# Counting the edges of a graph by one-hot products on TensorE instead of element scatters

## The chip, the cores and the metric

One NeuronCore of a Trainium2 chip runs the whole program. The metric is the device time of one execution in microseconds. Before the change the median of three runs is 4133.96 us (4128.29 to 4136.92).

## The reference

A graph of 6250 nodes with 128 features and 106,250 directed edges (the same list with source and destination exchanged is in it, and a loop at each node), sorted by destination. Four graph layers follow one another, each added to its input and layer-normalized per node. Cut to what matters:

```
edge_index = stack([src, dst])                       # 106250 edges, N = 6250 nodes
L0: three times  z = h + segment_sum(h[src], dst)    # sum over incoming edges
                 z = relu(batchnorm(z @ W1 + b1)) @ W2 + b2     # then relu(batchnorm) but for the last
L1: agg = segment_sum(x[dst], src) / max(out_degree, 1); relu(agg @ W1.T + b1) @ W2.T + b2
L2: agg = segment_sum(x[src], dst) / max(in_degree, 1);  relu(bn(agg @ Wl.T + bl + x @ Wr.T)) + x
L3: w = edge_weight / segment_sum(edge_weight, dst)[dst]
    neigh  = segment_max(relu(x @ Wp + bp)[src] * w, dst)       # then linear, normalize, relu: h
    neigh2 = segment_sum(h[src] * w, dst) / max(in_degree, 1)
    out = relu(h @ W2_self + neigh2 @ W2_neigh + b2)
```

## The kernel before, in words

The sums over edges are products with a dense 6250 x 6250 matrix: the entry (source, destination) of the counts is the number of edges between the two, small enough to be exact in bf16. Nodes lie in tiles of 125 (`TN`); ten blocks (`NBLK`) of five tiles make 625 destinations (`BLK`). Source node 125 j + p stands on partition p in tile j.

**Build** (up to the end of the first sum). ACT's queue first writes zeros over the ten blocks of `counts` in device memory (`zero_piece`, 8000 KB each). The edges are cut into 104 groups of 8 x 128. For each group SP's queue loads a row of neighbours' keys over 128 partitions (`keys_in`), VectorE compares each edge's key with those near it (L1024) and so gets the count for the first edge of each pair, and POOL writes the counts by eight indirect transfers of 128 single elements (L825). Between these POOL waits for VectorE's slots, for the zeros of the block, and for a plan made at run time (`dve_late_plan`) that keeps it from running ahead of the first sum. When a block has its counts, ACT's queue loads it in ten panels (`load_panel`): five source tiles by 625 destinations, held as 128 partitions of 640 columns each (`CJ`, 6400 bytes a row). TensorE multiplies x, split in three bf16 parts (`xpart`), with the panel (L516), and transposes the panel in tiles of 125 by 125 (L522). ACT copies the transposes out with sums along the rows (L730) and its queue stores them in `turned`, again as 128 partitions. SP's queue meanwhile writes zeros over the first seven of ten blocks of `shares`, the float32 matrix of edge weights (`blank_part`, 1600 KB a part, from 128 partitions), and VectorE works out edge weights between the groups (`dve_share_columns`, L949).

**Four passes** (`pe_dense`, n = 1 to 4). Each goes over the whole matrix in ten chunks (destinations) of ten panels, n = 3 over `turned` and the others over `counts`. SP's queue loads the panels into four buffers (`sp_cast_panels`, L491 and L488), ACT and VectorE cast them to float32r into three slots (L460, L457, L470), TensorE multiplies two float32r halves of the features with each (L594). A buffer is free when its panel has been cast. Between passes come batch norms, linear layers and transposes of rows. In the first pass ACT's queue also writes the zeros of the remaining three blocks of `shares` (`blank_slices`, by `ZEROS_AT`: one slice of 3200 KB a chunk and five at the end), and it waits for these before the next batch norm. POOL scatters the weights into `shares` by 832 indirect transfers of 128 elements (L855) beside the passes.

**Last stage.** The pooled features are stored to `table` (L1536), POOL gathers them per edge (L405), VectorE scans for the maximum, and TensorE sums with panels of `shares` (L1606). The results go to `out` (L1886). Table and out are stored from partitions 0 to 124:

```
sp.dma_start(table[c * BLK:(c + 1) * BLK, :].rearrange("(j p) f -> p j f", p=TN), pool_rows[c % 2])
sp.dma_start(out[d * BLK:(d + 1) * BLK, :].rearrange("(j p) f -> p j f", p=TN), end_rows_of[d])
```

Two rows of degrees go to device memory in the same way, from `rin[0:TN, :]` and `rdeg[0:TN, :]` (`store_degrees`, L641), with 4 bytes to a run. All order is written out by hand with semaphores; each queue takes its transfers in program order.

Of the kernel before, what the change touches and what calls it, by code (L numbers as in the profile page):

```python
# [40 lines left out]
ZBUILT = 7  # L41
ZEROS_AT = {"dense1": (1,) * 10, "taken1": 5, "dense2": (0,) * 10}
# [13 lines left out]
def build_program(nc, a, out):  # L56
# [3 lines left out]
    with ctx:  # L60
# [9 lines left out]
        key_rows = nc.dram_tensor("key_rows", [G, KRW], F32).ap()  # L70
        counts = nc.dram_tensor("counts", [NBLK + 1, CPIECE], BF16).ap()
# [5 lines left out]
        counts_flat = counts.rearrange("c (e o) -> (c e) o", o=1)  # L77
# [4 lines left out]
        def sb_with(name, shape, also, dt=F32R):  # L82
# [5 lines left out]
        X, CX = sb_with("X", ([128, N],), "CX")  # L88
        HH, XH = sb_with("HH", ([128, 6400],), "XH")
# [8 lines left out]
        panel = [PAN[:, :].bitcast(BF16)[:, u * SUBJ * CJ:(u + 1) * SUBJ * CJ].rearrange("p (j d) -> p j d", j=SUBJ)  # L98
                 for u in range(NPAN)]
        turned_panel = [w.rearrange("p j d -> p (j d)")[:, 0:TW] for w in panel]  # L100
        turned_tile = [w.rearrange("p (j d) -> p j d", j=SUBJ) for w in turned_panel]
        stage = [X[:, :].bitcast(BF16)[:, u * TW:(u + 1) * TW].rearrange("p (t k n) -> p t k n", t=TPB, n=TN)
                 for u in range(NTURN)]
        XP2F, CP = sb_with("XP2", ([128, 3200],), "CP")
        XP2 = XP2F[:, :].bitcast(BF16)
        xpart = [HH[:, 0:3200].bitcast(BF16).rearrange("p (j f) -> p j f", f=D),
                 HH[:, 3200:6400].bitcast(BF16).rearrange("p (j f) -> p j f", f=D),
                 XP2.rearrange("p (j f) -> p j f", f=D)]
# [17 lines left out]
        zneed_i = sb("zneed_i", [1, G], I32)  # L126
# [13 lines left out]
        val_slot = [sb(f"val_slot{b}", [128, GT], BF16) for b in range(2)]  # L140
# [6 lines left out]
        pneed_i, limits = plan_row[:, 0:G].bitcast(I32), plan_row[:, G:G + NBLK]  # L147
# [3 lines left out]
        gneed_f, gneed_i = plan_more[:, 0:NBLK], plan_more[:, NBLK:2 * NBLK].bitcast(I32)  # L151
# [30 lines left out]
        least = B[:, 2560 + 4 * T:2560 + 4 * T + G]  # L182
        far = PAN[0:G, 0:GE]
        zneed_f = PAN[0:1, 1024:1024 + G]
        base_f = PAN[0:1, 1280:1280 + G]
        group_no = PAN[0:1, 1536:1536 + G]
        pneed_f = PAN[0:1, 1664:1664 + G]
        due = PAN[0:1, 1792:1792 + NBLK]
        since = PAN[0:1, 2048:2048 + NBLK * G].rearrange("p (g c) -> p g c", c=NBLK)
        beyond = PAN[0:1, 2048:2048 + NBLK * G].rearrange("p (g c) -> p g c", c=NBLK)  # L190
        under = PAN[0:1, 2048:2048 + NBLK * G].rearrange("p (c g) -> p c g", g=G)
        most = B[:, 2560 + 4 * T + G:2560 + 4 * T + 2 * G]
        key_i = DEG[:, 0:T + 2 * GT].bitcast(I32)
        row_h = DEG[0:G, 848:848 + KRW].bitcast(I32)
# [300 lines left out]
        def pe_first_dense(pe):  # L495
# [34 lines left out]
            for b in range(2):  # L530
                chunk(0, b)
# [1761 lines left out]
        def either(eng, usual, general):  # L2293
# [3 lines left out]
            with eng.Else():  # L2297
                general()
# [457 lines left out]
```

## Time and profile before

| | |
|---|---|
| median of 3 runs | 4133.96 us (4128.29 to 4136.92) |
| profiled execution | 4135.47 us, span 4133.5 us |
| PE busy | 3099.5 us (75%) |
| POOL busy | 2481.7 us (60%) |
| DVE busy | 2215.5 us (54%) |
| ACT busy | 1752.1 us (42%) |
| moved by DMA | 1102.74 MB, mean 267 GB/s |
| build, to the last copy of the first sum | 0 to 1272.7 us |
| four passes, to the last matmul | to 2826.0 us |
| last stage | from 2900.3 us |

PE is TensorE, DVE VectorE, POOL GpSimd, SP the engine whose queue issues most transfers (SPq; ACTq is ScalarE's queue). The DMA share is the mean busy share of sixteen DMA engines: 1.0 means that all are at work. KB are 1024 bytes, MB and GB are powers of ten. The clock beside it is the one granted to TensorE, as a share of 2.4 GHz.

### The profile page before, as it was taken

Reading aid. Unit: us, or ns where it says so; the run is one execution under the profiler, and the core shown is the slowest. Engines: PE = TensorE matmul, PEld = TensorE weight load, DVE = VectorE, ACT = ScalarE, POOL = GpSimd, SP = SyncE. Lnnn points to the kernel's source line nnn. Section 1 sums busy time; section 2 is a strip of 40 time slices with the busy share of each in tenths; the row PEclk is TensorE's granted clock in tenths of the full one; section 3 lists DMA queues with packets and bytes.
Section 4 is the critical chain, followed back from the end, with each engine's and each line's share of the span. In section 5 each row is a group of like instructions: output and inputs, shape, how many; then the busy total and the mean of one; then the engine's idle time right before and its main releaser. Section 6 shows DMA issues by size and latency. Waiting matters only on the chain.

```text
span 4133.5 us, 62989 instructions
## 1 busy us (share of the span) xinstructions
PE 3099.5 (75%) x20849; PEld 2706.6 (65%) x20849; DVE 2215.5 (54%) x5844; ACT 1752.1 (42%) x3473; POOL 2481.7 (60%) x2510
## 2 busy tenths in 40 slices
PE   0004887555357799689979999997478989899998
PEld 0003665444346798589969988996467777777776
DVE  6866656666663543478872235444334444444446
ACT  0002555333236455467775546555233333333321
POOL 3677777776744444355465666551777777777740
PEclk9999998777688899899989989998689999999999
DMA  9999999899864899967748855882447767777764
GB/s 367 380 366 368 365 362 339 316 354 357 318 245 156 261 339 325 328 231 269 266 122 292 269 188 191 263 262 84 129 149 240 257 236 270 250 246 256 245 236 175
DMA packets 299608, 1102.74 MB, mean 267 GB/s; under 512 B 95680, under 2 KB 108255, under 8 KB 284112
## 3 DMA queue, kind: packets, MB, share of 16 engines
q1 hardware_dynamic: 154694, 740.02, 50.4%
q10 hardware_dynamic: 64778, 303.80, 19.6%
q0 software_dynamic: 79872, 55.32, 5.6%
q8 instruction: 175, 2.87, 0.3%
q14 instruction: 89, 0.73, 0.0%
HBM read 810.91 MB, written 337.16 MB: 278 GB/s over the span
## 4 chain that ended last, share of the span: by engine, by line
PE 36%; POOL 23%; DMA 18%; issue 10%; DVE 5%; ACT 4%; another core or an unknown queue 1%; ACTq 1%; POOLq 1%; DVEq 0%; SPq 0%
PE PS L594 22%; POOL PAN L405 19%; DMA counts<-SSB 7%; PE PS L516 5%; DMA PAN<-counts 4%; POOL counts L825 4%; DMA BB<-key_rows 3%; PE PS L1606 2%; DMA counts<-val_slot,idx_slot 2%; PE PS L522 2%; PE PS L572 1%; DVE CX L470 1%; ACT CX L460 1%; PE PS L1240 1%
## 5 line engine op out<-in xcount | busy, mean ns | idle before, releaser
L855 POOL DMA_INDIRECT shares<-dst_f,spare x832 | 841.7, 1012 | 771.3 <-DMA shares<-dst_f,spare 545.6
L825 POOL DMA_INDIRECT counts<-val_slot,idx_slot x832 | 812.4, 976 | 379.7 <-issue 281.7
L405 POOL DMA_INDIRECT PAN<-table,src_i x832 | 814.9, 979 | 355.0 <-issue 273.3
L516 PE MATMUL PS<-PAN,HH 125*128 125x375 bf16 x2000 | 361.3, 304 | 640.1 <-DMA PAN<-counts 640.0
L516 PEld LDWEIGHTS PS<-PAN,HH 125*128 125x128 bf16 x2000 | 179.7, 101 | 681.4 <-issue 508.5
L730 ACT ACTIVATE X<-PS 125x625 bf16<-125x625 bf16 x500 | 345.2, 692 | 492.6 <-PE PS L522 429.4
L594 PE MATMUL PS<-CX,XH 125*128 125x376 f32 x2000 | 471.8, 318 | 70.7 <-ACT CX L460 44.0
L594 PE MATMUL PS<-CX,XL 125*128 125x376 f32 x2000 | 464.4, 314 | 0.0
L1692 ACT ACTIVATE BB<-PAN,ew 128x128 f32<-128x128 f32 x832 | 254.2, 388 | 452.1 <-DMA PAN<-table,src_i 452.1
L470 DVE CAST CX<-PAN 125x3125 fp32r<-125x3125 bf16 x80 | 231.3, 2891 | 277.5 <-PE PS L594 233.8
L594 PEld LDWEIGHTS PS<-CX,XH 125*128 125x128 f32 x2000 | 318.3, 197 | 75.0 <-issue 41.6
L594 PEld LDWEIGHTS PS<-CX,XL 125*128 125x128 f32 x2000 | 317.7, 197 | 0.0
L594 PE MATMUL PS<-CP,XH 125*128 125x376 f32 (+1 forms) x1330 | 304.9, 310 | 14.7 <-ACT CP L460 8.9
L1024 DVE SCALAR_TENSOR_TENSOR ST<-BB,spare 128x255 bf16<-128x255 f32 x624 | 262.5, 484 | 80.0 <-DMA BB<-key_rows 69.7
L460 ACT ACTIVATE CX<-PAN 125x3125 fp32r<-125x3125 bf16 x80 | 224.7, 2813 | 190.1 <-PE PS L594 107.9
L594 PE MATMUL PS<-CP,XL 125*128 125x376 f32 (+1 forms) x1330 | 301.4, 308 | 0.0
L1606 PE MATMUL PS<-XP,HH 125*128 125x375 f32 (+1 forms) x1000 | 286.2, 434 | 13.4 <-DVE HH L1798 13.4
L1606 PE MATMUL PS<-PAN,HH 125*128 125x375 f32 (+1 forms) x1000 | 292.0, 441 | 2.4 <-issue 2.4
L949 DVE SCALAR_TENSOR_TENSOR DEG<-DEG 128x127 bf16 (+1 forms) x832 | 267.6, 354 | 9.2
L1785 DVE TENSOR_TENSOR DEG<-DEG,PS 128x375 f32<-128x375 f32 (+1 forms) x180 | 85.6, 479 | 324.6 <-PE PS L1606 324.6
L1758 DVE TENSOR_TENSOR_SCAN BB<-BB,PS 128x1024 f32<-128x1024 f32 x104 | 243.4, 2340 | 15.6 <-PE PS L1574 15.2
L470 DVE CAST CP<-PAN 125x3125 fp32r<-125x3125 bf16 x53 | 158.2, 2985 | 171.9 <-PE PS L594 146.4
(317 smaller groups left out, 6039.5 us busy)
## 6 DMA issues: line engine op xcount, KB each, us to landing
PAN<-counts SPq DMA_DIRECT2D x300, 800.0 KB
shares<-SSB SPq DMA_DIRECT2D x70, 1600.0 KB
counts<-SSB ACTq DMA_DIRECT2D x10, 8000.0 KB, 35.0
PAN<-counts ACTq DMA_DIRECT2D x100, 800.0 KB
XP<-shares SPq DMA_DIRECT2D x50, 1600.0 KB
PAN<-shares SPq DMA_DIRECT2D x50, 1600.0 KB
turned<-X ACTq DMA_DIRECT2D x100, 781.2 KB, 9.0
PAN<-turned SPq DMA_DIRECT2D x100, 781.2 KB
```

Source lines behind the costliest of these rows:

```text
L405: nc.gpsimd.indirect_dma_start(out=gbuf[g % 2][:, k, :], out_offset=None, in_=source, in_offset=bass.IndirectOffsetOnAxis(ap=src_i[:, t:t ...
L460: last = nc.scalar.activation(cast_tile(v), cast_source(v), ACT.Copy)
L470: nc.vector.tensor_copy(cast_tile(v), cast_source(v)).then_inc(cast_dve, 1)
L516: nc.tensor.matmul(dense_ps[b][h], xpart[part][0:TN, s * SUBJ + j, :], panel[u % NPAN][0:TN, j, lo:lo + w], start=(s == 0 and j == 0 and p ...
L594: last = nc.tensor.matmul(wide_ps[b][h][:, 0:w], halves[part][0:TN, s * SUBJ + j, :], cast_tile(v)[:, j, lo:lo + w], start=(s == 0 and j = ...
L730: nc.scalar.activation(stage[u % NTURN][0:TN, t, :, :], turn_ps[m][0:TN, :, 0:TN], ACT.Copy, accum_out=in_sums[:, s, bass.ds(i * (2 * TPB) ...
L825: nc.gpsimd.indirect_dma_start(out=counts_flat, out_offset=bass.IndirectOffsetOnAxis(ap=idx_slot[b][:, k:k + 1], axis=0), in_=val_slot[b][ ...
L855: nc.gpsimd.indirect_dma_start(out=shares_flat, out_offset=bass.IndirectOffsetOnAxis(ap=share_at[:, t:t + 1], axis=0), in_=share[:, t:t + ...
L949: last = nc.vector.scalar_tensor_tensor(out=share_junk[:, k * 128:k * 128 + 2 * HALO + 1], in0=half_key[:, bass.ds(lo, 2 * HALO + 1)], sca ...
L1024: last = nc.vector.scalar_tensor_tensor(out=junk[k], in0=KR[b][:, k * 128:k * 128 + NEAR], scalar=key_e[:, at(k, 1)], in1=mask[:, :], op0= ...
L1606: last = nc.tensor.matmul(part_ps[h], h_rows[0:TN, c * SUBJ + j, :], wpanel[u % NWP][0:TN, j, lo:lo + w], start=(j == 0), stop=(j == SUBJ ...
L1692: last = nc.scalar.activation(weighed[:, k, :], gbuf[g % 2][:, k, :], ACT.Copy, scale=ew[:, g * GT + k:g * GT + k + 1])
```

## The change

The scatters, the zeros of `counts`, the keys and the run-time plan go. Each tile t of 125 destinations is built on the chip: it is split in 25 groups of five neighbouring destinations, and a window of 128 edges is gathered for each (20 indirect loads in all). VectorE makes two one-hot matrices of a window's edges, source place in its tile (125 columns) and source tile times destination of the five (250 columns), and TensorE's product of the two is the count of each (125 x 250). ACT copies these to a tile of counts, 125 partitions by 6250 columns of bf16. TensorE multiplies its 50 sub-tiles with x (three bf16 parts and a column of ones for the degree, 385 columns, with the counts now as stationary operand) and transposes them. VectorE adds the parts; ACT copies the transposes and the first linear layer's result. SP's queue stores the tile of counts and the turned tile, and two zero parts of `shares` after each tile: all ten blocks now (`ZBUILT` 10). The passes' zeros go (`ZEROS_AT`). The panels of the passes become 125 partitions of 3125 columns without padding, and `counts` is laid out by destination tile, so that a panel of counts is read in runs of 625 elements. A graph whose windows do not fit takes the general path as before.

```diff
@@ -27,19 +27,25 @@
...
-ZBUILT = 7
-ZEROS_AT = {"dense1": (1,) * 10, "taken1": 5, "dense2": (0,) * 10}
...
+ZBUILT = 10
+ND = 5
+NTILE = N // TN
...
+HOTW = 256
+HOT_SIZES = (4, 4, 4, 4, 4, 4, 1)
+NHOT = len(HOT_SIZES)
+HOT_AT = {0: 0, 1: 1, 3: 2, 4: 3, 6: 4, 7: 5, 9: 6}
+HOT_RING = 4
+WIN = 128
+ZEROS_AT = {"dense1": (0,) * 10, "taken1": 0, "dense2": (0,) * 10}
...
@@ -67,14 +73,12 @@
...
-        counts = nc.dram_tensor("counts", [NBLK + 1, CPIECE], BF16).ap()
+        counts = nc.dram_tensor("counts", [NTILE, 128, N], BF16).ap()
         turned = nc.dram_tensor("turned", [NBLK, 128, NBLK * TW], BF16).ap()
...
-        panel = [PAN[:, :].bitcast(BF16)[:, u * SUBJ * CJ:(u + 1) * SUBJ * CJ].rearrange("p (j d) -> p j d", j=SUBJ)
-                 for u in range(NPAN)]
...
+        panel = [PAN[:, :].bitcast(BF16)[:, u * SUBJ * CJ:u * SUBJ * CJ + TW] for u in range(NPAN)]
...
+        count_tile = [w.rearrange("p (j d) -> p j d", d=TN) for w in
+                      (BB[0:TN, 0:TW].bitcast(BF16), BB[0:TN, 3200:3200 + TW].bitcast(BF16))]
+        stage = [w.rearrange("p (s f) -> p s f", s=NBLK) for w in
+                 (PAN[0:TN, 0:TW].bitcast(BF16), PAN[0:TN, 3200:3200 + TW].bitcast(BF16))]
...
+        def cast_to(v):
+            return cast_slot(v).rearrange("p (j t f) -> p j t f", j=SUBJ, t=TPB)
+
         def cast_source(v):
             n, u = 1 + v // (NBLK * NSUB), v % (NBLK * NSUB)
-            return (turned_tile if n == 3 else panel)[u % NPAN][0:TN, :, 0:BLK]
+            if n == 3:
+                return panel[u % NPAN][0:TN, :].rearrange("p (j t f) -> p j t f", j=SUBJ, t=TPB)
+            return panel[u % NPAN][0:TN, :].rearrange("p (t j f) -> p j t f", j=SUBJ, t=TPB)
...
                 if n == 3:
-                    sp.dma_start(turned_panel[u % NPAN], turned[c:c + 1, :, s * TW:(s + 1) * TW].rearrange(
-                        "a p f -> (a p) f")).then_inc(panel_in[u % NPAN], 16)
+                    sp.dma_start(panel[u % NPAN][0:TN, :], turned[c, 0:TN, s * TW:(s + 1) * TW]
+                                 ).then_inc(panel_in[u % NPAN], 16)
                 else:
-                    sp.dma_start(panel[u % NPAN].rearrange("p j d -> p (j d)"),
-                                 piece(counts, c)[:, s * SUBJ * CJ:(s + 1) * SUBJ * CJ]
+                    sp.dma_start(panel[u % NPAN][0:TN, :].rearrange("p (t f) -> p t f", t=TPB),
+                                 counts[c * TPB:(c + 1) * TPB, 0:TN, s * BLK:(s + 1) * BLK].rearrange("t p f -> p t f")
                                  ).then_inc(panel_in[u % NPAN], 16)
...
+            def bundle(t, m):
+
+                g = t * NHOT + m
+                ring, to = hot_slot(t, m)
+                pe.wait_ge(hot_ready, g + 1)
+                if g > 1:
+                    pe.wait_ge(hot_kept, g - 1)
+                for k in range(HOT_SIZES[m]):
+                    last = nc.tensor.matmul(to[:, k, 0:ND * NTILE], hot[:, ring, k, 0:TN],
+                                            hot[:, ring, k, 128:128 + ND * NTILE], start=True, stop=True)
+                last.then_inc(hot_full, 1)
+
+            def sums_and_turns(t, s):
+
+                if s == 0:
+                    pe.wait_ge(hot_kept, NHOT * (t + 1))
+                    if t:
+                        pe.wait_ge(agg_kept, t)
+                if t == 0:
+                    pe.wait_ge(xp_ready, s + 1)
+                n = t * NSUB + s
+                if n > 1:
+                    pe.wait_ge(turns_kept, n - 1)
+                for k in range(SUBJ):
+                    j = s * SUBJ + k
+                    nc.tensor.matmul(agg_wide, count_tile[t % 2][:, j, :], x_wide[0:TN, j, :], start=(j == 0),
+                                     stop=False)
+                    last = nc.tensor.transpose(turn_ps[n % 2][0:TN, k, 0:TN], count_tile[t % 2][:, j, :],
+                                               ident_h[0:TN, 0:TN])
+                last.then_inc(turns_full, 1)
+                if s == NSUB - 1:
+                    nc.tensor.matmul(agg_ps3, ident_h[0:TN, 0:TN], x_wide[0:TN, t, 0:3 * D],
+                                     start=False, stop=True).then_inc(agg_made, 1)
...
+            for t in range(NTILE + 4):
+                if t == 2:
+                    for c in range(1, NBLK):
+                        turn_keys(c)
                 for s in range(NSUB):
-                    u = b * NSUB + s
-                    pe.wait_ge(xp_ready, s + 1)
-                    pe.wait_ge(panel_in[u % NPAN], i * (16 * uses) + 16 * (u // NPAN + 1))
-                    for j in range(SUBJ):
-                        for part in range(3):
-                            for h, (lo, w) in enumerate(((0, HALF), (HALF, BLK - HALF))):
-                                nc.tensor.matmul(dense_ps[b][h], xpart[part][0:TN, s * SUBJ + j, :],
-                                                 panel[u % NPAN][0:TN, j, lo:lo + w],
-                                                 start=(s == 0 and j == 0 and part == 0), stop=False)
-                        m = (u * TPB + j) % 2
-                        pe.wait_ge(turn_taken, i * (2 * NSUB * TPB) + (u * TPB + j + 3))
-                        for k in range(SUBJ):
-                            last = nc.tensor.transpose(turn_ps[m][0:TN, k, 0:TN],
-                                                       panel[u % NPAN][0:TN, k, j * TN:(j + 1) * TN],
-                                                       ident_h[0:TN, 0:TN])
-                        last.then_inc(turn_full, 1)
-                    if s == 3 and not (isinstance(i, int) and b == 0):
-                        linear(i if b else i - 1, 1 - b)
-                add_own(dense_ps[b], lambda t: bass.ds(i * (2 * TPB) + (b * TPB + t), 1)).then_inc(dense_full, 1)
-
-            for b in range(2):
-                chunk(0, b)
-            with pe.Fori(1, NBLK // 2) as i:
-                for b in range(2):
-                    chunk(i, b)
-            linear(NBLK // 2 - 1, 1)
-            pe.wait_ge(lin_taken, NBLK + 2)
-
-        def add_own(to, tile):
-
-            for t in range(TPB):
-                h, lo = (0, t * TN) if t < 3 else (1, t * TN - HALF)
-                for part in range(3):
-                    last = nc.tensor.matmul(to[h][:, lo:lo + TN],
-                                            xpart[part][0:TN, tile(t), :].rearrange("p a f -> p (a f)"),
-                                            ident_h[0:TN, 0:TN], start=False, stop=(part == 2 and t in (2, 4)))
-            return last
+                    if t < NTILE and s in HOT_AT:
+                        bundle(t, HOT_AT[s])
+                    if 0 <= t - 1 < NTILE:
+                        sums_and_turns(t - 1, s)
+                    if s == 3 and 0 <= t - 2 < NTILE:
+                        turn_rows(t - 2)
+                    if s == 6 and 0 <= t - 3 < NTILE:
+                        linear(t - 3)
...
+            def keep_bundle(t, m):
+
+                g = t * NHOT + m
+                act.wait_ge(hot_full, g + 1)
+                if m == 0 and t > 1:
+                    act.wait_ge(agg_made, t - 1)
+                    act.wait_ge(tile_out[t % 2], 16 * (t // 2))
+                n, first = HOT_SIZES[m], 4 * m
+                nc.scalar.activation(
+                    count_tile[t % 2].rearrange("p j (k d) -> p k j d", d=ND)[:, first:first + n, :, :],
+                    hot_slot(t, m)[1][:, 0:n, 0:ND * NTILE].rearrange("p k (j d) -> p k j d", d=ND), ACT.Copy
+                ).then_inc(hot_kept, 1)
+
+            def keep_turns(t, s):
+
+                n = t * NSUB + s
+                act.wait_ge(turns_full, n + 1)
+                if s == 0 and t > 1:
+                    act.wait_ge(turned_out[t % 2], 16 * (t // 2))
+                nc.scalar.activation(stage[t % 2][:, s, :].rearrange("p (k n) -> p k n", k=SUBJ),
+                                     turn_ps[n % 2][0:TN, :, 0:TN], ACT.Copy).then_inc(turns_kept, 1)
...
+            def store_tile(t):
+                sp.wait_ge(hot_kept, NHOT * (t + 1))
+                sp.dma_start(counts[t, 0:TN, :], count_tile[t % 2].rearrange("p j d -> p (j d)")
+                             ).then_inc(tile_out[t % 2], 16)
+
+            def store_turned(t):
+                sp.wait_ge(turns_kept, NSUB * (t + 1))
+                sp.dma_start(turned[:, 0:TN, t * BLK:(t + 1) * BLK].rearrange("s p f -> p s f"), stage[t % 2]
+                             ).then_inc(turned_out[t % 2], 16)
...
+            blanks = 0
+            for t in range(NTILE + 1):
+                if t < NTILE:
+                    store_tile(t)
+                if t:
+                    store_turned(t - 1)
+                while blanks < min(10 * ZBUILT, (t + 1) * 10 * ZBUILT // NTILE):
+                    blank_part(*divmod(blanks, 10))
+                    blanks += 1
...
+            def window(k, c):
+                nc.gpsimd.indirect_dma_start(
+                    out=win_to[k][:, c, :], out_offset=None, in_=pairs,
+                    in_offset=bass.IndirectOffsetOnAxis(ap=first_i[0:BPC, k, c:c + 1], axis=0)).then_inc(win_rest[k] if c else win_first[k], 16)
...
+            def bundle(t, m):
+
+                c, at = divmod(t * BPT + 4 * m, BPC)
+                g = t * NHOT + m
+                ring = hot_slot(t, m)[0]
+                if g >= HOT_RING:
+                    dve.wait_ge(hot_full, g - HOT_RING + 1)
+                for k in range(HOT_SIZES[m]):
+                    nc.vector.tensor_scalar(hot[:, ring, k, 0:TN], iota_h[:, 0:TN], p_cols(c)[:, at + k:at + k + 1], None,
+                                            ALU.is_equal)
+                    last = nc.vector.tensor_scalar(hot[:, ring, k, 128:128 + ND * NTILE], iota_h[:, 0:ND * NTILE],
+                                                   q_cols(c)[:, at + k:at + k + 1], None, ALU.is_equal)
+                last.then_inc(hot_ready, 1)
...
+            def keep_rows(t):
+
+                dve.wait_ge(agg_made, t + 1)
+                if t > 1:
+                    dve.wait_ge(agg_turned, t - 1)
+                nc.vector.tensor_copy(rin[0:TN, t:t + 1], agg_wide[:, 3 * D:3 * D + 1])
+                nc.vector.tensor_reduce(out=agg_rows[t % 2], in_=agg_ps3.rearrange("p (q f) -> p f q", q=3), axis=AX.X,
+                                        op=ALU.add).then_inc(agg_kept, 1)
...
+                    if m in ((4, 6) if t % 4 else (1, 4, 6)) and 3 <= t < NTILE and shares_made[0] < T // GT:
+                        part(dve, shares_made[0])
+                        shares_made[0] += 1
```

## Rows read from the trace of the kernel before

**Rows 1.** The page's slices: mean busy share of the DMA engines, in tenths.
```profile
DMA  9999999899864899967748855882447767777764
```
**Rows 2.** Windows of the whole core: PE, PEld, DVE, ACT, POOL, clock, DMA share, GB/s.
```profile
400.00:500.00 100.00, 84.12 (x832) 66.75 (x831) 64.79 (x365) 59.07 (x155) 76.03 (x79) 0.95 1.01 366
...
1500.00:1600.00 100.00, 91.48 (x609) 89.84 (x608) 45.04 (x22) 50.91 (x25) 45.63 (x47) 0.97 0.91 326
...
2200.00:2300.00 100.00, 100.00 (x683) 98.56 (x682) 28.14 (x22) 57.58 (x23) 62.44 (x55) 1.00 0.84 271
```
**Rows 3.** The chain that ended last: start us, us, what.
```profile
1228.57 0.81 PE PS L516 x6
1229.66 0.81 PE PS L516 x6
...
1271.97 0.76 ACT AA L622 x2
...
1684.04 14.14 DMA shares<-blank
...
1726.29 2.01 ACT CX L457 x5
...
2805.69 20.29 PE PS L594 x140
...
2900.30 1.97 POOL PAN L405
```
**Rows 4.** DMA issues of the whole span: queue, count, KB each, us to landing.
```profile
PAN<-counts SPq DMA_DIRECT2D x300, 800.0 KB
shares<-SSB SPq DMA_DIRECT2D x70, 1600.0 KB
...
shares<-blank ACTq DMA_DIRECT2D x15, 3200.0 KB, 15.5
...
out<-BB SPq DMA_DIRECT2D x10, 312.5 KB
```
**Rows 5.** Timeline of SP's queue: start us, us spent issuing.
```profile
1275.08 1.93 SPq L491 DMA_DIRECT2D PAN<-counts  x4
...
4092.06 34.97 SPq L1886 DMA_DIRECT2D out<-BB  x10
```
**Rows 6.** Windows of a burst of panels and of the out stores.
```profile
1277.00:1284.00 7.00, 4.03 (x8) 2.07 (x8) 0.57 (x4) 6.11 (x8) 3.71 (x4) 0.62 1.02 418
...
4098.00:4123.00 25.00, 17.04 (x103) 14.99 (x101) 19.48 (x68) 5.09 (x18) 0.00 (x0) 0.92 0.36 107
```
**Rows 7.** Windows of 1 us during the table stores.
```profile
2888.00:2889.00 1.00, 0.83 (x8) 0.64 (x6) 0.00 (x0) 0.69 (x1) 0.00 (x0) 1.00 0.36 105
...
2892.00:2893.00 1.00, 0.00 (x0) 0.00 (x0) 0.00 (x0) 0.00 (x0) 0.00 (x0) 1.00 0.35 102
```
**Rows 8.** DMA view of 2088 to 2112 us: share in 40 slices; packets, MB, share.
```profile
DMA  2445656996999997949999999954555565320000
...
q10 hardware_dynamic: 6255, 0.03, 28.9%
```
**Rows 9.** DMA view of 100 to 280 us (zeros, keys, scatters).
```profile
DMA packets 21592, 67.15 MB, mean 373 GB/s; under 512 B 4321, under 2 KB 4321, under 8 KB 21589
```
**Rows 10.** Timeline of VectorE, right after the flag is known.
```profile
33.21 0.25 DVE L2519 CAST base_i<-PS 1x104 int32<-1x104 f32 x1 [1.07 <-DVEq L2517]
```
**Rows 11.** Groups of instructions: shapes, count, busy us, mean ns, idle before.
```profile
L730 ACT ACTIVATE X<-PS 125x625 bf16<-125x625 bf16 x500 | 345.2, 692 | 492.6 <-PE PS L522 429.4 <-issue 61.3 <-ACT X L730 0.5
...
L949 DVE SCALAR_TENSOR_TENSOR DEG<-DEG 128x127 bf16 x736 | 240.5, 355 | 9.0
...
L873 DVE SCALAR_TENSOR_TENSOR PAN<-PAN,dst_f 128x832 f32<-128x832 f32 x1 | 1.0, 1026 | 0.0
...
L1842 DVE TENSOR_SCALAR keyloc<-keyloc 128x832 f32<-128x832 f32 x1 | 0.6, 593 | 0.0
...
L910 DVE CAST ident_h<-ident 128x128 bf16<-128x128 f32 x1 | 0.2, 226 | 0.0
...
L855 POOL DMA_INDIRECT shares<-dst_f,spare x832 | 841.7, 1012 | 771.3 <-DMA shares<-dst_f,spare 545.6
```

More of the change, by code:

```diff
@@ new lines, in chosen @@
+            def chosen(c0, c1):
+                n = c1 - c0
+                less = block_q[:, c0:c1, :]
+                limit = thr[:, c0:c1].unsqueeze(2).to_broadcast([BPC, n, WIN])
+                dve.wait_ge(win_rest[0] if c0 else win_first[0], 16 * n)
+                placed_after(dve, nc.vector.tensor_tensor(out=less, in0=win[0][:, c0:c1, :, 0], in1=limit, op=ALU.is_lt))
+                placed_after(dve, nc.vector.tensor_reduce(out=first_f[0:BPC, 2, c0:c1], in_=less, axis=AX.X, op=ALU.add))
+                nc.vector.tensor_tensor(out=first_i[0:BPC, 1, c0:c1], in0=first_f[0:BPC, 1, c0:c1],
+                                        in1=first_f[0:BPC, 2, c0:c1], op=ALU.add).then_inc(first_at, 1)
@@ new lines, in keys @@
+            def keys(c0, c1, temps):
+                n = c1 - c0
+                q, p = block_q[:, c0:c1, :], block_p[:, c0:c1, :]
+                limit = thr[:, c0:c1].unsqueeze(2).to_broadcast([BPC, n, WIN])
+                dve.wait_ge(win_rest[1] if c0 else win_first[1], 16 * n)
+                placed_after(dve, nc.vector.tensor_tensor(out=q, in0=win[1][:, c0:c1, :, 0], in1=limit, op=ALU.subtract))
+                divided(dve, (temps[0], p, temps[1]), win[1][:, c0:c1, :, 1], TN, 0.496)
+                placed_after(dve, nc.vector.scalar_tensor_tensor(out=temps[0], in0=temps[0], scalar=float(ND), in1=q,
+                                                                 op0=ALU.mult, op1=ALU.add))
+                placed_after(dve, nc.vector.tensor_scalar(q, q, float(ND), 1000.0, ALU.is_ge, ALU.mult))
+                nc.vector.tensor_tensor(out=q, in0=q, in1=temps[0], op=ALU.add).then_inc(keys_made, 1)
@@ new lines, in dve_build @@
+            placed_after(dve, nc.vector.tensor_copy(iota_h[:, :], iota_f[:, :]))
+            dve.wait_ge(first_at, 1)
+            chosen(0, 1)
+            dve.wait_ge(x_in, 16)
+            for s in range(3):
+                split_x(s)
+            first_temps = [PAN[0:BPC, 5120 + WIN * k:5120 + WIN * (k + 1)].unsqueeze(1) for k in range(2)]
+            keys(0, 1, first_temps)
+            chosen(1, NBLK)
+            for s in range(3, 6):
+                split_x(s)
+            dve.wait_ge(keys_kept, 1)
@@ L2388, in _ @@
         def _(act):
-            act.wait_ge(source_zero, 1)
-            zero_piece(act, 0)
             load_flag(act)
@@ L2616, in _ @@
             nc.tensor.transpose(PS[0:G, 128:256], most, ident[:, :]).then_inc(lohi_ps, 1)
+            for lo, hi in ((0, 512), (512, T)):
+                last = nc.tensor.matmul(first_ps[:, lo:hi], ones[0:1, 0:BPC], dst_f[0:1, lo:hi], start=True, stop=True)
+            last.then_inc(first_row, 1)
             pe.wait_ge(lohi_done, 2)
@@ L2732 @@
         "src_t": edges(np.asarray(inputs["src"]), T + 2 * GT, 0),
-        "src_key_t": edges(np.asarray(inputs["src"]), T + 2 * GT, N),
+        "pairs": np.ascontiguousarray(np.stack([
+            np.concatenate([padded[1:-1], np.full(2 * WIN, N, dst.dtype)]),
+            np.concatenate([np.asarray(inputs["src"]), np.zeros(EP + 2 * WIN - E, dst.dtype)])], axis=1)).reshape(1, -1),
         "src_flat": edges(np.asarray(inputs["src"]), T, N).T.reshape(1, EP).copy(),
```

567 lines of the change are left out of this document (231 added, 336 removed).

## The prediction

> **What bounds the kernel now.** I read the page's slices first, then tables by window, the chain of waits, and the DMA issues. The span is 4133.5 us of a 4135.5 us execution; the 2.0 us around it I keep, and that execution lies 0.04% above the median of 4133.96. The slices show the DMA engines at 0.9 or more over most of the first 1000 us [rows 1]: the build is bound by data movement, not by an engine. In it the DMA share is 1.01 at 366 GB/s, while TensorE is busy 84% and VectorE 65% [rows 2]. The last copy of the first sum ends at 1272.7 us. Then come four passes over the edge matrix; their last matmuls end at 2826.0 us, and at 2900.3 us the gathers of the last stage start [rows 3]. In a pass TensorE is 100% busy and the DMA share is 0.84 [rows 2]: loads are hidden, but with little room. So the question of this change is how fast its new transfers run.
>
> **The row that decides: 125 partitions.** Before, all traffic of the build and the passes moves as 128 rows: panels of 800 KB and zeros among them [rows 4]. Three transfers go out from 125 partitions: table, out, degrees. The out stores are queued back to back (SP spends 35 us issuing ten [rows 5]), so their rate is that of the transfers: over 25 us they move 107 GB/s at a DMA share of 0.36, close to 5/16 = 0.31 [rows 6]. The table stores plateau at 102 to 108 GB/s and 0.35 to 0.36 [rows 7]. The degree store has 6255 packets of 4 bytes, 28.9% of 16 engines over 24 us, 111 engine-us; it is active some 21 us, so again about 5 engines at once, at nearly 300 packets per us; so a limit on packets at the out stores' 205 per us is no explanation [rows 8]. Four panels of 128 rows, issued in 1.9 us [rows 5], move 418 GB/s at a share of 1.02 [rows 6]. A transfer over 125 partitions gets about five engines, one over 128 sixteen. The change cuts every count and turned transfer to rows 0:125: stores of counts, stores of turned, and all 400 panel loads of the passes.
>
> No row shows a *load* over 125 partitions. The Trainium skill, "DMA: Bandwidth & Descriptors", section "Why a DMA increments its semaphore by 16 and not by 1", says that a transfer from SP or ACT runs on the largest number of engines up to 16 that divides the slowest dimension of both sides; for 125 that is 5, for loads as for stores. The stores here agree (0.36 of 16), and by the rule no load is spared.
>
> **Rate of five engines.** Bounds: 107 GB/s (512-byte rows) and 418 x 5/16 = 131 GB/s (6400-byte rows). The new rows are 1250 bytes (loads of counts, stores of turned), 6250 (loads of turned) and 12500 (stores of counts). For loads I take 120, the middle. In the build, stores and zeros mix; there a full set of engines moved 373 GB/s [rows 9], 23.3 per engine, so 117 for five.
>
> **Build, part by part.**
> - Removed: 82 MB of zeros for the counts ahead of the first panel, 104 loads of keys, 832 element scatters, 100 panel loads. All this lay under the 1270 us.
> - Startup. The flag is known at 33 us as before [rows 10]. Then ten compares over 832 columns, 10 us at the 1026 ns of such an operation [rows 11]; two rounds of gathers, about 10; keys and splits of x, some 12; one-hots, splits and remaining keys of tile 0, some 35. I take 100 us to the first store of a tile (70 to 130).
> - DMA per tile (50 tiles), on the five engines: 125 x 12500 bytes = 1.56 MB of counts at 117 GB/s, 13.4 us; turned the same, 13.4 us; two zero parts of 1600 KB over all sixteen, 205 KB per engine, at 23.3 GB/s 8.8 us. These share SP's queue: 35.6 us per tile, 1780 us. With the bounds: 31.7 us (131; zeros 26.1 per engine) to 38.8 (107; zeros at 21.4), 1585 to 1940.
> - TensorE per tile: 25 products of 250 columns, 50 sums of 385, 50 transposes of 125, 31,750 columns; 2500 columns take 1.09 us at full clock (0.81 us groups starting 1.09 apart [rows 3]), so 14 us, 28 at half clock.
> - ACT per tile: ten copies of 625 columns at 692 ns [rows 11], and at the same 1.1 ns a column six of 1000 (1.1 us each), one of 250 and two of 125: 14 us.
> - VectorE per tile: 50 one-hots, 25 of 125 and 25 of 250 columns. No row has this form. Nearest are the cast of 128 columns at 226 ns and the scalar operation of 832 at 593 [rows 11]: 226 + 290 ns a pair, 12.9 us a tile; overlapped and twice as fast 6.4, at one column per cycle 18. Share columns, 832 x 355 ns moved between them, add 6.4 us a tile. 13 to 25 us.
> - All three run beside the DMA. They restart when a store two tiles back frees its buffer; by then more than one tile's transfers are queued. None reaches the 35.6 us. If that cover went (all transfers on sixteen engines), about 18 us a tile would show; that is the rival below.
> - Queues: on SP the tile stores, turned stores and zeros stand in order; a store that waits for a tile holds back zeros behind it, but SP passes to panel loads only after the last turned store. POOL has 20 gathers in place of 832 scatters: 1 us each, off the path after startup.
>
> Build ends: 100 + 1780 = 1880, plus 3 to the first panel. BatchNorm, second linear layer and first rows lie beside the last turned store and four panels.
>
> **Passes.** A panel is 781,250 bytes: at 120 GB/s 6.51 us, 400 of them 2604 us (2385 to 2920). A chunk of ten takes 65 us; before, TensorE at 100% was the pace and loads kept up with it, so now casts (whatever the new source order costs them) and matmuls wait on loads. Between passes the loads idle once the four panel buffers are full, 26 us. In the first gap the next cast came 28 us after the 14.1 us wait for zeros ended [rows 3]; the other gaps are longer, but have three casts ahead. I take 26 us over three gaps (0 to 80). Last cast and matmuls: 7 us.
> - Zeros of the weight matrix: 15 slices of 3200 KB leave the passes [rows 4]. Their gain (TensorE is 91% busy in the first pass against 100% in the third [rows 2], some 34 us, and the 14.1 us wait) has nothing to act on, as loads over five engines bind.
> - The 832 share scatters take 842 us and wait 771 [rows 11], 1613 us in all, beside passes that now last 2600.
>
> **Tail.** From 2826.0 us to the end at 4133.5, untouched by the diff: 1307 us.
>
> Sum: 100 + 1780 + 3 + 2604 + 26 + 7 + 1307 + 2 = 5829 us, 41% above before. Both bounds: 70 + 1585 + 3 + 2385 + 0 + 7 + 1307 + 2 = 5359, and 130 + 1940 + 3 + 2920 + 80 + 7 + 1307 + 2 = 6389.
>
> **Rivals.**
> - *Transfers run on all sixteen engines* (faster). For it: the 418 GB/s of a 128-row burst. Against: three different 125-row transfers at five engines' worth. It decides if a 781 KB panel lands at over twice 131 GB/s. Then a tile costs 6.4 MB at 373 GB/s, 17 us, near VectorE's 13 to 25: 18 us. Build: 100 + 900 = 1000, 270 earlier; the first pass loses its zeros, 34 us, and the 14.1 us wait: 4135 - 270 - 48, about 3817 us. Chance 0.05.
> - *Stores take five engines, loads sixteen.* For it: every 125-row row is a store. Against: same shape of access. Build 1883, the rest as before less 48 us: 1883 + (4135 - 1273) - 48 = 4697 us. Chance 0.04.
> - *Row length costs nothing.* Five engines, each at its burst rate of 26.1 GB/s for 1250-byte rows too: 100 + 1585 + 3 + 2385 + 26 + 7 + 1307 + 2 = 5415 us. Against: the 107 GB/s of 512-byte rows. The Trainium skill, "DMA: Bandwidth & Descriptors", section "Specifications", names 512 bytes as enough for line rate; the 512-byte rows here ran at 21.4 of 26.1 GB/s per engine, so the trace does not bear it out in full. Chance 0.15.
> - That the change does not do what it says I see no row for.
>
> **Chances.** Forecast 0.76, the others as above. Range 5300 to 6450: it holds the forecast and the third rival, and leaves out the first two and some of the edges. Differences under 0.2% can't be told from none in a measurement of this kernel. Faster 0.05, same 0.01, slower 0.94.
>
> **What would show it.** Right: in the build a DMA share near 0.48 (five engines always, eleven for zeros alone, 8.8 of 35.6 us) instead of 1.0, tiles 32 to 39 us apart, all engines under half busy; in the passes 110 to 130 GB/s, a share near 0.33, a chunk every 60 to 72 us, casts released by panel loads; the last stage unchanged at 1307 us. Wrong: panels landing in 3 us, or a tile every 18 us; or, with five engines shown, a panel time outside 6.0 to 7.3 us, and then the rate is the step that failed.

## The result, and the profile after

The changed kernel takes 6008.02 us (median of 10 runs, 5960.01 to 6144.62) against 4132.75 us for the kernel before (10 runs): ratio 1.4515, 95% interval 1.4468 to 1.4563, 45% slower. The forecast of 5829 us is 3% short of it, inside the range. The ratio is of the fast runs alone (median 6000 us), and both profiled executions (6094.72 and 6097.84 us) are among the slow ones, so a part of what is read from them may not be in the median. Stages below are read from the first and add up to 87 us more than the median.

The page's slices of the changed kernel (tenths of busy time, tenths of the clock, mean DMA share, GB/s):

```profile
PE   2544444444444566666666666677666568998998
...
PEclk9777777777776778778777788878877779999999
DMA  3444444444444333333333333333333237777775
GB/s 135 176 174 170 173 181 174 173 173 172 173 181 157 109 117 117 116 90 129 113 104 104 96 139 133 133 125 110 117 117 117 94 104 240 257 254 239 262 244 187
```

The row of nines in [rows 1] is gone. For four fifths of the execution the DMA engines stand at 0.3 to 0.4, and TensorE is at 0.4 to 0.7. Nothing looks saturated, and that is the picture to recognise: five of sixteen engines at full work give a mean share of 0.31. The page's shares of the chain that ended last say the same, since two thirds of it is waiting for transfers or SP's queue issuing them (the 14% of POOL are the last stage's gathers):

```profile
DMA 40%; SPq 27%; POOL 14%; issue 6%; ACT 5%; PE 4%; DVE 4%; ACTq 1%; POOLq 0%; DVEq 0%
DMA PAN<-counts 20%; SPq L811 16%; POOL PAN L416 13%; DMA turned<-PAN 12%; SPq L500 9%; DMA PAN<-turned 8%; PE PS L1644 1%; ACT CX L469 1%; SPq L816 1%; SPq L821 1%; ACT CP L469 1%; ACT CX L466 1%; ACT CB L469 1%; ACTq L705 1%; PE PS L636 1%
```

SP's issues (count, then shortest, median and longest ns of one, then first and last start in us) give the stages:

```profile
L500 SPq DMA_DIRECT2D PAN<-counts x300: 252/6788/12570, 1964.4 to 4754.5; - x150
L497 SPq DMA_DIRECT2D PAN<-turned x100: 249/250/7077, 3422.9 to 4042.6; - x100
L821 SPq DMA_DIRECT2D turned<-PAN x50: 362/3018/4585, 134.7 to 1935.1; - x50
...
L816 SPq DMA_DIRECT2D counts<-BB x50: 281/2044/3058, 116.5 to 1898.5; - x50
...
L811 SPq DMA_DIRECT2D shares<-SSB x100: 386/3475/33715, 116.8 to 1932.2; - x100
```

The first tile is stored at 116.5 us, the turned ones follow every (1935.1 - 134.7) / 49 = 36.7 us, the first panel is loaded at 1964.4 us, the last matmuls of the passes end at about 4783 us. Windows (columns as in [rows 2]) of the build, of the first, second, third and fourth pass, and of single stretches:

```profile
1000.00:1500.00 500.00, 220.86 (x1701) 189.94 (x1701) 199.79 (x1187) 190.33 (x250) 0.00 (x0) 0.73 0.48 176
...
2250.00:2450.00 200.00, 127.71 (x627) 119.77 (x628) 45.73 (x22) 54.70 (x27) 109.34 (x114) 0.82 0.34 117
...
3100.00:3300.00 200.00, 127.65 (x577) 120.51 (x576) 69.56 (x26) 61.65 (x167) 98.67 (x104) 0.76 0.34 104
...
3650.00:3850.00 200.00, 135.93 (x680) 127.31 (x679) 26.36 (x21) 61.02 (x24) 0.00 (x0) 0.81 0.32 133
...
4300.00:4500.00 200.00, 130.75 (x624) 120.37 (x624) 44.38 (x25) 52.76 (x21) 0.00 (x0) 0.80 0.33 117
```

Counts land at 117 GB/s (6.68 us a panel of 781,250 bytes), turned panels at 133 (5.87 us), where the passes of before moved 271 to 326 GB/s with TensorE 91 to 100% busy [rows 2]. Within single tiles of the build:

```profile
1097.00:1125.00 28.00, 15.21 (x127) 13.24 (x125) 14.80 (x86) 12.78 (x18) 0.00 (x0) 0.80 0.33 115
1125.00:1133.00 8.00, 0.30 (x1) 0.29 (x2) 0.00 (x0) 1.05 (x2) 0.00 (x0) 0.50 1.02 392
...
601.00:607.00 6.00, 0.00 (x0) 0.00 (x0) 0.00 (x0) 0.00 (x0) 0.00 (x0) 0.50 0.11 35
609.00:615.00 6.00, 0.00 (x0) 0.00 (x0) 0.00 (x0) 0.00 (x0) 0.00 (x0) 0.50 1.02 389
623.00:637.00 14.00, 10.24 (x91) 8.83 (x89) 12.62 (x77) 7.17 (x12) 0.00 (x0) 1.00 0.31 103
```

The 125-row stores run at a share of 0.31 to 0.33, the 128-row zeros at 1.02, one after the other, and the compute engines stand still while the zeros run. In a few tiles the stores end slowly, as at 601 us, with less than two engines at work for some 6 us; this is rare, as only 19 of the 1815 windows of 1 us between 120 and 1935 us have a share below 0.2. TensorE's granted clock is at 0.50 (1.2 GHz) where it stands still, as at 601 and 609 us, and at 1.00 (2.4 GHz) once it has been fed.

### The profile page after: what moved, and what is told of

Its sections match the earlier page's. It is cut to its first block, busy times and chain, and to the rows that moved or that the text cites. A ratio compares the mean times of both kernels' runs of the same rounds, so it can differ in the third digit from the quotient of the medians.

```text
span 6093.0 us, 59013 instructions
## 1 busy us (share of the span) xinstructions
PE 3808.9 (63%) x21633; PEld 3338.1 (55%) x21633; DVE 2248.4 (37%) x6179; ACT 2091.3 (34%) x3413; POOL 1648.6 (27%) x1695
## 4 chain that ended last, share of the span: by engine, by line
DMA 40%; SPq 27%; POOL 14%; issue 6%; ACT 5%; PE 4%; DVE 4%; ACTq 1%; POOLq 0%; DVEq 0%
DMA PAN<-counts 20%; SPq L811 16%; POOL PAN L416 13%; DMA turned<-PAN 12%; SPq L500 9%; DMA PAN<-turned 8%; PE PS L1644 1%; ACT CX L469 1%; SPq L816 1%; SPq L821 1%; ACT CP L469 1%; ACT CX L466 1%; ACT CB L469 1%; ACTq L705 1%; PE PS L636 1%
## 5 line engine op out<-in xcount | busy, mean ns | idle before, releaser
L543 PE MATMUL PS<-XR,BB 125*125 125x385 bf16 x2500 | 682.2, 363 | 937.0 <-ACT PAN L763 918.4
L543 PEld LDWEIGHTS PS<-XR,BB 125*125 125x125 bf16 x2500 | 376.7, 151 | 1038.8 <-ACT PAN L763 930.1
L763 ACT ACTIVATE PAN<-PS 125x625 bf16<-125x625 bf16 x500 | 346.9, 694 | 732.2 <-DMA turned<-PAN 648.7
L545 PE MATMUL PS<-ident_h,BB 125*125 125x125 bf16 x2500 | 581.3, 233 | 0.0
L752 ACT ACTIVATE BB<-PS 125x1000 bf16<-125x1000 f32 (+1 forms) x350 | 423.8, 1211 | 380.9 <-DMA counts<-BB 316.0
L636 PEld LDWEIGHTS PS<-CP,XH 125*128 125x128 f32 x1330 | 258.4, 240 | 302.0 <-issue 292.5
L1037 DVE TENSOR_SCALAR XP<-iota_h,ew 128x125 bf16<-128x125 bf16 x750 | 189.9, 253 | 536.5 <-PE PS L526 536.3
L545 PEld LDWEIGHTS PS<-ident_h,BB 125*125 125x125 bf16 x2500 | 383.4, 153 | 0.0
L1039 DVE TENSOR_SCALAR XP<-iota_h,ST 128x250 bf16<-128x250 bf16 x1250 | 350.5, 280 | 0.0
L469 ACT ACTIVATE CP<-PAN 125x3125 fp32r<-125x3125 bf16 x60 | 169.0, 2816 | 435.7 <-DMA PAN<-counts 305.3
```

Source lines behind the costliest of these rows:

```text
L469: last = nc.scalar.activation(cast_to(v), cast_source(v), ACT.Copy)
L543: nc.tensor.matmul(agg_wide, count_tile[t % 2][:, j, :], x_wide[0:TN, j, :], start=(j == 0), stop=False)
L545: last = nc.tensor.transpose(turn_ps[n % 2][0:TN, k, 0:TN], count_tile[t % 2][:, j, :], ident_h[0:TN, 0:TN])
L636: last = nc.tensor.matmul(wide_ps[b][h][:, 0:w], halves[part][0:TN, s * SUBJ + j, :], cast_tile(v)[:, j, lo:lo + w], start=(s == 0 and j = ...
L752: nc.scalar.activation(count_tile[t % 2].rearrange("p j (k d) -> p k j d", d=ND)[:, first:first + n, :, :], hot_slot(t, m)[1][:, 0:n, 0:ND ...
L763: nc.scalar.activation(stage[t % 2][:, s, :].rearrange("p (k n) -> p k n", k=SUBJ), turn_ps[n % 2][0:TN, :, 0:TN], ACT.Copy).then_inc(turn ...
```

## The experiments

Theory: a transfer over 125 partitions runs on five DMA engines, one over 128 on sixteen, and this alone makes the 45%. Rivals: the length and scatter of the new rows; the serial chain of a tile; stores alone. SR and LR below are the partitions of the build's stores and of the passes' loads (125 in the changed kernel); `count_all` and `stage_all` are the two tiles with SR partitions.

**All on 128 rows.** Three rows of padding, zeroed once at the start.

```
-  sp.dma_start(counts[t, 0:TN, :], count_tile[t % 2]...)
+  sp.dma_start(counts[t, 0:SR, :], count_all[t % 2])
-  sp.dma_start(turned[:, 0:TN, ...].rearrange("s p f -> p s f"), stage[t % 2])
+  sp.dma_start(turned[:, 0:SR, ...].rearrange("s p f -> p s f"), stage_all[t % 2])
-  sp.dma_start(panel[u % NPAN][0:TN, :], turned[c, 0:TN, ...])      # and the same for counts
+  sp.dma_start(panel[u % NPAN][0:LR, :], turned[c, 0:LR, ...])
```

> Stores of counts, stores of turned and all panel loads move 128 partitions (three rows of padding, zeroed once), row lengths and order as in the changed kernel. Theory (a transfer over 125 partitions runs on five DMA engines, one over 128 on sixteen): the build's DMA share goes from 0.47 to near 1 while it lasts, a tile takes 17.4 us by data movement (6.48 MB at 373 GB/s) or about 20 where the engines of the build take over, the build ends near 1100 us instead of 1964; a pass takes about 360 to 380 us again, TensorE at 95 to 100%; total 3850 to 4050 us. Rival (it is the length and scatter of the rows, 1250 bytes in runs of 625 elements, not the number of partitions): nothing of this moves, 5980 to 6060 us.

Measured 3855.42 us (4 runs), ratio to before 0.9312 (0.9279 to 0.9346). Windows of its build and of its third pass, and SP's issues:

```profile
200.00:600.00 400.00, 354.42 (x3007) 307.69 (x3006) 342.02 (x2046) 329.26 (x445) 0.00 (x0) 0.97 0.98 367
...
1900.00:2000.00 100.00, 100.00 (x680) 98.07 (x679) 29.17 (x22) 59.16 (x25) 60.80 (x53) 1.00 0.87 285
```
```profile
L505 SPq DMA_DIRECT2D PAN<-counts x300: 359/360/1983, 1041.7 to 2529.3; - x150
...
L826 SPq DMA_DIRECT2D turned<-PAN x50: 359/1247/2778, 146.4 to 1022.3; - x50
```

A tile takes 17.9 us, the build ends at 1041.7 us, TensorE is 100% busy in the pass and the clock is back. Row lengths, layout and the tile's chain are those of the changed kernel, so the two rivals that rest on them fall as causes of the 45%. The whole loss sits in three partitions.

**Loads alone, stores alone.**

```
SR, LR = TN, 128      # loads_on_128;   stores_on_128: SR, LR = 128, TN
```

> Only the 400 panel loads of the passes move 128 partitions; the stores of the build stay at 125 (the padding rows in device memory are written once at the start). Theory (five engines, loads as well as stores): build unchanged, to 1950 to 1970 us, passes as in the kernel before, 1500 to 1560 us; total 4770 to 4870 us. Rival (loads are not slow by their partitions, only stores are): no change, about 6000 us. Rival (row length): no change.

> Only the stores of counts and of turned move 128 partitions; the panel loads stay at 125. Theory (five engines): the build ends near 1100 to 1150 us, the passes take 2720 to 2780 us as in the changed kernel, total 5120 to 5230 us. Rival (the tile's own chain over VectorE, TensorE and ACT sets the 36.7 us of a tile and the stores only follow it): build unchanged, about 6000 us.

Measured 4726.72 and 5196.95 us, one run each. Against the second profile of the changed kernel (6097.84) the loads give 1371 us and the stores 901, together 2272; both at once gave 2242. Against the median of 6008 us it is 1281 + 811 = 2092, and 2153 at once. Either way they add within 3%, as build and passes follow one another. The build with 125-row stores and a pass with 128-row loads (loads alone), then the build and a pass the other way round (stores alone):

```profile
500.00:1000.00 500.00, 235.63 (x1806) 202.73 (x1806) 207.88 (x1230) 203.45 (x266) 0.00 (x0) 0.74 0.49 182
2100.00:2200.00 100.00, 100.00 (x687) 98.07 (x686) 46.18 (x23) 61.00 (x30) 58.70 (x62) 1.00 0.85 258
```
```profile
200.00:600.00 400.00, 354.80 (x3001) 308.19 (x3000) 343.06 (x2052) 329.52 (x442) 0.00 (x0) 0.97 0.98 367
1200.00:1400.00 200.00, 130.52 (x631) 121.79 (x630) 54.08 (x23) 54.32 (x27) 109.23 (x114) 0.79 0.34 117
```

And the stores of turned with loads alone:

```profile
L825 SPq DMA_DIRECT2D turned<-PAN x50: 747/2398/3648, 157.3 to 1882.5; - x50
```

Loads alone came out 43 us below its expectation: its tiles are 35.2 us apart ((1882.5 - 157.3) / 49), not 36.7, though the stores are the same (182 GB/s in the first of its windows, 176 in the changed kernel's build). Why isn't shown: the changed kernel's own runs lie up to 185 us apart, more than the 49 x 1.5 = 74 us of this.

**The kernel before, with its panel loads on 125 rows.**

```
-  sp.dma_start(panel[u % NPAN].rearrange("p j d -> p (j d)"), piece(counts, c)[:, ...])
+  sp.dma_start(panel[u % NPAN][0:TN, :, :].rearrange("p j d -> p (j d)"), piece(counts, c)[0:TN, ...])
   # and the same for turned_panel
```

> The kernel before, with one thing changed: the 400 panel loads of the four passes move partitions 0 to 124 in place of 0 to 127 (800 KB panels in rows of 6400 bytes, turned ones of 6250; nothing of the build). Theory (five engines by the partitions alone): a panel takes 6.0 to 6.2 us (800,000 bytes at 131 to 133 GB/s), a pass 620 to 700 us instead of about 360 to 390, the total 5150 to 5350 us, with the build and the last stage as they were. Rival (what makes the passes long is the new layout of counts and panels, not the partition count): 4120 to 4150 us, no change.

Measured 5301.42 us (one run), 28% above the run before beside it. The build ends as it was (first panel at 1276.3 us, before 1275.1 [rows 5]); in its fourth pass the contiguous 6400-byte rows run at the upper bound that the forecast took from [rows 6], 131 GB/s:

```profile
3500.00:3700.00 200.00, 137.97 (x689) 127.33 (x690) 50.95 (x28) 55.51 (x23) 0.00 (x0) 0.84 0.32 131
```

So it is not the new layout: three rows fewer spoil the old one too.

**126 and 127 rows.** A number of rows that isn't 128 could be slow as such. 126 is divided by 14, 127 by nothing up to 16.

```
SR, LR = 126, 126     # all on 126 rows;   loads on 127: SR, LR = 128, 127
```

> As e2_all_on_128_rows, with 126 partitions in place of 128: one row more than the changed kernel. Theory (the transfer runs on the largest number of engines up to 16 that divides its rows: 125 gives 5, 126 gives 14): in a burst of panels the DMA share is 14/16 = 0.88, in the build the fourteen engines carry 3.15 MB / 14 + 3.28 MB / 16 = 430 KB each a tile against 405 KB in e2, so 19 us a tile against 17.9; total 3880 to 3960 us. Rival (only a multiple of 16 rows, or the full 128, gets more than five engines): 5980 to 6100 us as the changed kernel.

> As e2_all_on_128_rows (stores on 128), with the panel loads of the passes on 127 partitions, a prime number. Theory (largest divisor): one engine. At the 23.4 GB/s that one of five moved in the counts panels and the 26.6 in the turned ones, a panel takes 33.9 and 29.8 us, the passes 300 x 33.9 + 100 x 29.8 = 13,150 us, the total 15,000 to 16,200 us, DMA share near 0.06. Rival (any number that is no multiple of 16 falls to five engines): 5150 to 5250 us as e4. Rival (rows are dealt out in near equal parts over sixteen engines): 3850 to 3900 us.

127 rows for the loads: 15,610.84 us, inside the expectation. 126 rows: 4408.5 us, 450 us above it and 1600 below the rival (one run each). The first burst of panels on 125 rows (changed), 126, 127 and 128, in this order:

```profile
1968.00:1973.00 5.00, 4.65 (x16) 2.41 (x16) 3.72 (x9) 3.35 (x5) 2.02 (x4) 1.00 0.34 120
```
```profile
1515.00:1520.00 5.00, 1.40 (x2) 0.84 (x3) 1.26 (x4) 4.12 (x6) 1.98 (x3) 0.74 0.93 328
```
```profile
1040.00:1045.00 5.00, 5.00 (x14) 2.59 (x13) 1.93 (x5) 2.48 (x4) 2.52 (x3) 0.71 0.08 23
```
```profile
1044.00:1049.00 5.00, 1.91 (x5) 1.03 (x4) 0.35 (x1) 5.00 (x7) 2.21 (x3) 0.84 1.05 371
```

Shares of 0.34, 0.93, 0.08 and 1.05 stand by 5/16 = 0.31, 14/16 = 0.88, 1/16 = 0.06 and 1: what counts is the largest divisor up to 16, not being near 128. One row more than 125 nearly triples the rate, two more make it one engine's 23 GB/s. The Trainium skill, "DMA: Bandwidth & Descriptors", section "Why a DMA increments its semaphore by 16 and not by 1", states this rule; the loads of all four counts agree with it, and the stores of 125 and 128 (127 rows were never stored). What went past my 3960 us at 126 rows is nearly all in the build: its tiles are (1488.6 - 147.0) / 49 = 27.4 us apart, not 19. Its stores of turned, and three windows of one tile of it:

```profile
L826 SPq DMA_DIRECT2D turned<-PAN x50: 344/2064/3017, 147.0 to 1488.6; - x50
...
592.00:600.00 8.00, 6.67 (x35) 5.64 (x36) 2.96 (x20) 5.57 (x7) 0.00 (x0) 0.55 0.89 286
602.00:608.00 6.00, 6.00 (x54) 5.21 (x52) 5.50 (x34) 5.77 (x9) 0.00 (x0) 1.00 0.28 83
608.00:612.00 4.00, 2.85 (x25) 2.37 (x24) 4.00 (x24) 0.16 (x1) 0.00 (x0) 1.00 0.08 35
```

Fourteen engines begin the stores and don't end together: for 6 us some four or five are left, then about one. It is so in nearly every tile: 204 of the 1341 windows of 1 us from 147 to 1488 us have a share below 0.2. I counted them as equals. Why some lag was not tried.

**The changed kernel again, and without scatters.** In the second pass panels land at 104 GB/s from about 2960 us on, not at 117.

> The changed kernel once more, nothing edited, for a second profile to compare with. The profile in hand has an execution of 6094.7 us, above the median of 6008, and in it the panels of the second pass land at 104 GB/s from about 2960 us on, where they landed at 117 before and in the same pass before that. If that stretch is a property of the kernel, it is there again at the same place and the second pass takes 760 us again; if it is a disturbance of that one execution, the second pass takes about 700 us and the whole about 6000 us.

> The changed kernel without the 832 indirect transfers of POOL that put the edge weights into shares (left out: the weights, so the last stage computes with zeros). It asks why the panels of the second pass land at 104 GB/s from about 2960 us on and why the end of the first pass is slower too. Theory (the scatters share the same DMA engines, and cost more where they are then): both stretches run at 117 GB/s, the second pass takes 700 to 715 us instead of 760, the total 6020 to 6050 us against 6095 in the two profiles of the changed kernel. Rival (something else in that pass, its row sums or a disturbance from outside): the stretch stays at 104, total 6080 to 6100 us.

```
-  nc.gpsimd.indirect_dma_start(out=shares_flat, ...).then_inc(shares_out[begun % 3], 16)
+  pool.sem_inc(shares_out[begun % 3], 16)
```

The stretch is there again at its place (first line below, 103 GB/s), so it is no disturbance of one execution; whether a run near the median has it isn't shown. Without scatters the total is 6091.15 us (one run); the second pass is at 110 and the first, which had 117, falls to 106 (the other two lines):

```profile
3100.00:3300.00 200.00, 131.42 (x575) 124.04 (x575) 69.57 (x26) 61.65 (x167) 96.55 (x101) 0.73 0.34 103
```
```profile
2250.00:2450.00 200.00, 125.02 (x576) 117.12 (x576) 42.33 (x21) 48.40 (x23) 0.00 (x0) 0.77 0.32 106
...
3100.00:3300.00 200.00, 129.93 (x596) 121.55 (x595) 77.11 (x27) 64.02 (x175) 0.00 (x0) 0.76 0.33 110
```

My theory of the scatters fell. The share stays at 0.32 to 0.34, so the five engines are at work and slower. Only panels in runs of 1250 bytes show it in these traces; what makes it come and go stays open. In the second pass it is worth some 50 us of the 6095.

**Padded, with the zeros where they were.** On 128 rows the build is bound by data movement; this gives three tenths of the zeros back to the first pass.

```
-ZBUILT = 10
+ZBUILT = 7
-ZEROS_AT = {"dense1": (0,) * 10, "taken1": 0, "dense2": (0,) * 10}
+ZEROS_AT = {"dense1": (1,) * 10, "taken1": 5, "dense2": (0,) * 10}
```

> e2_all_on_128_rows with the zeros of shares divided as in the kernel before: seven of ten blocks in the build, fifteen slices of 3200 KB in the first pass. In e2 the build is bound by data movement (368 GB/s, share 0.98, 17.9 us a tile for 6.48 MB), while TensorE is busy 15.5 to 16 us of a tile. Theory (that bound is the price of the zeros): with 5.46 MB a tile data movement needs 14.9 us and the engines' 16 to 16.5 us take over, so the build ends 70 to 95 us earlier, the first pass pays 35 to 50 us back; total 3800 to 3850 us against 3855. Rival (the build is bound by its engines' chain already, the share of 0.98 only fills what they leave): the build gains under 20 us, the first pass costs 35 to 50, total 3870 to 3910 us.

Measured 3786.49 us (4 runs), ratio to before 0.9171 (0.9150 to 0.9192): a version that beats both kernels, and by more than either theory expected. A window of its build, and two of SP's issues:

```profile
200.00:600.00 400.00, 383.43 (x3399) 340.98 (x3398) 384.12 (x2323) 372.01 (x500) 0.00 (x0) 1.00 0.95 357
```
```profile
L505 SPq DMA_DIRECT2D PAN<-counts x300: 359/360/5228, 929.6 to 2455.4; - x150
...
L826 SPq DMA_DIRECT2D turned<-PAN x50: 359/360/1916, 147.7 to 919.0; - x50
```

Tiles are (919.0 - 147.7) / 49 = 15.7 us apart and the first panel is loaded at 929.6 us, 112 us before the version with all zeros; TensorE and VectorE are 96% busy at a DMA share of 0.95, so engines and data movement are nearly in balance, and which of them binds isn't shown. The gain is larger than the 70 to 95 us expected because a tile takes less than the 16 to 16.5 us that I took for the engines. Of it 69 us are left in the total.

## Why the prediction was right, point by point

- *A transfer over 125 partitions gets about five engines, loads too.* Shown: by the share (0.34 in the burst above), by adding three rows, by taking them from the kernel before, and by 126 and 127. The mean shares came out as forecast too: 0.48 in the build, 0.32 to 0.34 in the passes.
- *Rate of the loads, 120 GB/s.* 117 for 1250-byte rows, 133 for 6250-byte rows; 300 x 6.68 + 100 x 5.87 = 2591 us against 2604. That 120 came so near the mean of the two is in part luck, as one lies below it and one above. The bounds, 107 and 131, were a little narrow: turned panels went past the upper one, and the slow stretches below the lower. The rival that row length costs nothing fails: 23.4 against 26.6 GB/s per engine. The Trainium skill, "DMA: Bandwidth & Descriptors", section "Specifications", sets line rate from 512 bytes; 1250-byte runs here stay 12% under the 6250-byte rows, so the measurement decides.
- *A tile 35.6 us, from 13.4 + 13.4 + 8.8.* 36.7 us. Stores and zeros do follow one another, as the windows at 1097 and 1125 us show: about 28 us of stores and 8 of zeros, where the sum has 26.8 and 8.8. The slow end at 601 us is too rare to make the difference. Build term: 1847.9 us from the first store to the first panel load, 65 more than the sum's 1780 + 3.
- *Startup 100 us.* 116.5, inside 70 to 130.
- *Compute hidden.* Per tile TensorE was busy 16 us, VectorE 14.7 and ACT 14.0 (36.7 x 220.86, 199.79 and 190.33 out of 500). None of this shows in the 36.7, as the DMA engines have no gap in it (0.33, then 1.02, in the two windows). Freed on 128 rows a tile takes 17.9 us, the "about 18" of the first rival, whose 3817 us stand by 3855 measured. That rival had the kernel right and only the engine count wrong.
- *Gaps of the passes, 26 us, and 7 at the end.* This is the mis-sized term. The passes took 1964.4 to 4783, about 2819 us: 228 over the steady rate, where the sum had 33. In a kernel bound by loads each stretch in which these idle is lost for good, and there were more than the three I counted:

```profile
2060.00:2080.00 20.00, 0.82 (x3) 0.86 (x4) 0.00 (x0) 3.79 (x2) 10.19 (x11) 0.50 0.40 42
2700.00:2720.00 20.00, 11.73 (x32) 6.19 (x32) 10.61 (x26) 13.34 (x24) 11.49 (x12) 0.76 0.08 19
3480.00:3500.00 20.00, 17.00 (x102) 14.84 (x101) 17.38 (x68) 17.14 (x62) 3.83 (x4) 0.96 0.29 30
4110.00:4130.00 20.00, 18.61 (x94) 16.55 (x95) 8.61 (x37) 6.94 (x16) 0.00 (x0) 0.67 0.01 1
4770.00:4784.00 14.00, 10.35 (x40) 9.76 (x40) 3.75 (x5) 2.82 (x1) 0.00 (x0) 0.63 0.09 30
```

  The first of these is in no gap: right after the store of 6250 degrees ([rows 8] has the other such store) ACT's queue stands 36.1 us at its issue at L705, its casts wait, and the buffers fill. The row of it, from the chain:

```profile
2039.98 36.14 ACTq L705
```

  Against 117 GB/s (133 for the third) these windows lose 13 + 17 + 15 + 20 + 10 = 75 us. The slower stretches lose some 70 us (about 104 GB/s against 117, in the second pass and at the end of the first); the rest lies beside these windows and in about 11 MB that ACT's queue moves on the same engines. All of this is read from the trace, not tested.
- *Tail untouched, 1307 us.* 6093 - 4783 = 1310.

The sum's error against the profiled execution is 17 + 65 - 13 + 195 + 3 = 267 us, of 6095. Against the median it is 179 us; there is no trace of a run near the median, so which of these terms are smaller there stays open.

## What to carry to other kernels

Before cutting padding off a tile, look at what number of partitions the transfers then have: 128 to 125 saves 2.3% of the bytes and here cost two thirds of the rate (120 against 371 GB/s in the bursts above). A mean DMA share near 0.31 with every engine half idle, and a chain made of "DMA" and "SPq", was the mark of it here, and a few transfers of that shape in the old trace were enough to forecast it. The idea beside such a slip can still be good: padded, and with its zeros spread again, the one-hot build takes 8% off the old kernel.

## What the runs showed of the hardware that was not expected

- With 126 rows, on fourteen engines, a tile took much longer than 14/16 of the rate of 128 would give: 27.4 us against 17.9, the engines ending at different times (shares 0.89, 0.28, 0.08).
- An issuing queue seems to be held up by its own transfers: SP spends up to 33.7 us issuing one zero part of the changed kernel, behind stores over five engines, and with 128-row stores the same line issues two parts in 12 to 14 us.
- The rate of 1250-byte loads over five engines wanders between 104 and 117 GB/s at one and the same share, with or without scatters beside it.
